# Eight rows of layer norm and router ahead of attention, the rest as tasks of a table over its steps

## The chip, the core and the metric

The kernel runs on one core of a Trainium2 chip. The metric is the time on the device in microseconds (us). The engines are named as the profile names them: PE (matmul, with PEld for its weight loads), DVE (VectorE), ACT (ScalarE), POOL (GpSimd) and SP, which here issues nearly all DMAs. Each has its own instruction stream, in order; they meet at semaphores.

## The reference

The input `x` has 16 rows of 512 tokens of 128 numbers. Each token is layer-normed; the result `xn` feeds two branches whose sum is added to `x`:

```python
xn = _layernorm(x, axis=-1)
# attention: 16 heads of 8, rope on q and k
qkv = (x @ Wqkv + bqkv).reshape(B, L, 3, H, Hd)
scores = jnp.einsum('bhqd,bhkd->bhqk', q, k) / math.sqrt(Hd)
probs = jax.nn.softmax(scores, axis=-1)
out = jnp.einsum('bhqk,bhkd->bhqd', probs, v)          # then @ Wout + bout
# experts: 16 of them; each takes the 32 best tokens of every row
router_logits = jax.nn.silu(hidden_states @ router_w1) @ router_w2
expert_probs = jax.nn.softmax(router_logits.transpose(0, 2, 1), axis=-1)
expert_weights, token_indices = jax.lax.top_k(expert_probs, cap)    # cap = 32
gate = jax.nn.silu(jnp.einsum('becd,edf->becf', expert_inputs, w1))
value = jnp.einsum('becd,edf->becf', expert_inputs, w2)
expert_out = jnp.einsum('becf,efd->becd', gate * value, w3)
x = x + attention(xn) + scatter_add(expert_out * expert_weights)
```

Attention of a row needs only that row. An expert needs its chosen tokens of all rows, so top-k over all rows stands ahead of the first expert. Top-k works on 128 partitions at a time: 8 rows of 16 experts each, so it is done in two halves, rows 0 to 7 and rows 8 to 15.

## The kernel before

**First phase.** For each row b of 16: SP loads x (L296); DVE computes the statistics (L803 to L817); POOL takes the power to -1/2 (L978) and applies it (L972, four instructions); PE transposes the row (L484), ACT copies it out (L690), PE multiplies it by the router's first weights (L490), ACT takes tanh (L695), DVE makes the hidden row (L796), and PE the 16 logits (L476), which ACT scales (L670) and sends to DRAM, from where they are loaded again with one row and expert per partition. The normed rows and their transposes also go to DRAM. Among the SP instructions stands one DMA that copies the whole input to the output (L360), onto which both branches are later added.

**Lead-in.** Attention of a row has 16 steps, one for 4 heads against 128 keys. Each step issues four pairs: a score product whose row maximum DVE takes (L527, then L836), for a step 12 steps ahead (`LEAD`), and the same scores again less that maximum (L540), which ACT turns into exponentials (L777). The score products for the maximum use three PSUM banks, so PE can be at most three of them ahead of DVE. Once a step PE also multiplies by V (L552, eight instructions as the profile counts them), so consecutive starts of L552 measure a step. Ahead of step 0 stand the 48 maxima of the first 12 steps, and on DVE the top-k: `next_eight` (L881 to L886) finds eight maxima, their indices, and removes them; four rounds per half, eight in all, and then `weights` (L891 to L896).

**Steps with tasks.** After step s of each row, `TASK_AT` puts at most one task on PE, in one PSUM bank (`misc`) which is handed on in turn: q, k and v of later rows (L505, L510), c0 and c1 (the maxima transposed, L517), xe, gate0, value0, gate1, value1, y0, y1 of one expert per row (L619, L626, L632), and o (attention's output, L560). Steps 0, 8 and 15 of a row have none. A gate's bank is given back only when ACT has taken tanh (L759) and DVE has multiplied (L934), so the task after a gate waits for both; other tasks give it back after one copy. ACT copies the V product out every fourth step (L731), and the next L552 waits for that.

**SP and POOL.** SP's DMAs stand in one order, with waits between them, among them eight small DMAs for each set of maxima (`move_cmax`, L400). POOL splits q and k of a row into three parts (`split_qk`), gathers the tokens of each expert, scales and adds expert outputs, and normalises.

## Time and profile before

| | us |
|---|---|
| median of 3 runs | 978.43 (976.45 to 979.96) |
| the profiled execution, its own time | 980.26 |
| its span in the profile | 978.5 |
| DVE's first maximum (L836) | 115.85 |
| attention's step 0 starts on PE | 157.36 |
| last product with V (L552) starts | 949.43 |

The span is the time from the first to the last instruction of the core. PE is busy for 831.8 us of it, DVE for 758.9, ACT for 670.1, POOL for 411.2. The mean granted TensorE clock is 0.928 of full speed. So the program has three parts: 157.4 us until attention begins, 792.1 us in which 256 steps run, and 29.1 us behind the last of them.

### The profile page before, as it was taken

To read this page: it belongs to the slowest core of one execution; us is meant where nothing else is said; L and a number is where in the kernel's file an instruction comes from. 1 tells how busy PE (TensorE), PEld (TensorE's weight loads), DVE (VectorE), ACT (ScalarE), POOL (GpSimd) and SP (SyncE) were. 2 spreads that over 40 slices of the span, in tenths; PEclk is the share of its full clock that TensorE was granted. 3 is DMA by queue.
4 is the path that set the end of the run, shared out by engine and by line. 5 is a ranking of instruction groups with operands and counts; after the bars stand their busy time and mean duration, and the time that the engine had idled before them with its cause. 6 is when DMAs were issued, how large, how long until landed. Compare 5 with 4: busy or idle time off the path is not lost.

```text
span 978.5 us, 15015 instructions
## 1 busy us (share of the span) xinstructions
PE 831.8 (85%) x5034; PEld 305.2 (31%) x5034; DVE 758.9 (78%) x1395; ACT 670.1 (68%) x1322; POOL 411.2 (42%) x379
## 2 busy tenths in 40 slices
PE   3656485999999999999999999999999999989880
PEld 1211131333333333333333333333333333333230
DVE  6625597888888889789898888897989898989400
ACT  1322103878888888778888777787888878878860
POOL 6967203233435353534444433435262625233132
PEclk9988655999999999899999899998999999999995
DMA  4598340334545454535454545363636363632222
GB/s 144 160 307 234 124 127 19 105 56 132 97 137 91 138 92 127 100 112 108 129 102 134 93 103 124 74 151 68 158 71 158 59 158 60 159 60 32 41 26 40
DMA packets 87567, 107.90 MB, mean 110 GB/s; under 512 B 16514, under 2 KB 60035, under 8 KB 84355
## 3 DMA queue, kind: packets, MB, share of 16 engines
q1 hardware_dynamic: 67266, 93.83, 35.1%
q0 software_dynamic: 19712, 12.59, 9.9%
q8 instruction: 40, 0.66, 0.3%
q10 hardware_dynamic: 512, 0.53, 0.2%
q14 instruction: 37, 0.30, 0.1%
HBM read 58.14 MB, written 51.90 MB: 112 GB/s over the span
## 4 chain that ended last, share of the span: by engine, by line
PE 54%; DVE 17%; ACT 11%; POOL 7%; issue 6%; DMA 3%; SPq 1%; ACTq 0%; POOLq 0%; DVEq 0%
PE psum L552 22%; PE psum L527 18%; DVE mx L836 12%; ACT probsT L777 6%; POOL probsT L972 5%; PE psum L626 4%; PE psum L505 3%; ACT oT L731 3%; DVE gated L934 2%; PE psum L540 2%; PE psum L632 2%; PE psum L560 2%; PE psum L510 2%; ACT th L759 2%; POOL rstd L978 2%
## 5 line engine op out<-in xcount | busy, mean ns | idle before, releaser
L836 DVE TENSOR_REDUCE mx<-psum 128x1 f32<-128x512 f32 x1024 | 645.6, 681 | 94.2 <-PE psum L527 87.6
L777 ACT ACTIVATE probsT<-psum 128x512 f32<-128x512 f32 x1024 | 563.6, 602 | 159.2 <-PE psum L540 157.0
L527 PE MATMUL psum<-k_stack,q_stack 24*128 24x512 f32 x1024 | 326.2, 519 | 23.5 <-DVE mx L836 20.7
L540 PE MATMUL psum<-q_stack,k_stack 26*128 26x512 f32 x1024 | 312.6, 504 | 2.0 <-ACT probsT L777 1.2
L552 PE MATMUL psum<-probsT,v_ones 128*32 128x512 f32 x2048 | 279.8, 618 | 16.1 <-ACT oT L731 16.0
L527 PEld LDWEIGHTS psum<-k_stack,q_stack 24*128 24x128 f32 x1024 | 129.8, 189 | 374.8 <-DVE mx L836 359.4
L540 PEld LDWEIGHTS psum<-q_stack,k_stack 26*128 26x128 f32 x1024 | 122.5, 184 | 18.0 <-ACT probsT L777 15.2
L1016 POOL DMA_INDIRECT out_dram<-ys,idx_all x64 | 101.4, 1585 | 19.2 <-issue 14.6
L1026 POOL TENSOR_TENSOR onorm<-num,rden_all 128x512 f32<-128x512 f32 x16 | 20.3, 1270 | 199.0 <-DMA rden_all<-rden_dram 199.0
L626 PE MATMUL psum<-xe,w 128*128 128x512 f32 x128 | 72.0, 645 | 10.1 <-DVE gated L934 8.0
L1004 POOL DMA_INDIRECT xg<-xn_rows,idx_all x64 | 62.5, 976 | 19.8 <-issue 19.8
L1030 POOL TENSOR_TENSOR att_sum<-att,bout_bv 128x512 f32<-128x512 f32 x16 | 20.3, 1268 | 117.8 <-ACT att L736 117.8
L552 PEld LDWEIGHTS psum<-probsT,v_ones 128*32 128x32 f32 x2048 | 42.4, 109 | 83.4 <-ACT probsT L777 54.9
L1010 POOL TENSOR_TENSOR ys<-y_raw,w_all 128x512 f32<-128x512 f32 x16 | 16.5, 1034 | 117.9 <-ACT y_raw L764 111.2
L505 PE MATMUL psum<-xT,wqk 128*128 128x512 f32 x60 | 42.0, 788 | 10.6 <-DMA xT<-xT_dram 9.8
L972 POOL TENSOR_SCALAR probsT<-probsT,mean,rstd 128x128 f32<-128x128 f32 x64 | 50.2, 798 | 1.7
L991 POOL TENSOR_TENSOR full<-raw,consts 128x512 f32<-128x512 f32 x32 | 40.4, 1284 | 19.0 <-ACT raw L658 18.6
L934 DVE SCALAR_TENSOR_TENSOR gated<-th,psum 128x512 f32<-128x512 f32 x32 | 22.0, 687 | 26.6 <-ACT th L759 26.6
L998 POOL TENSOR_TENSOR split<-full,split 128x512 fp32r<-128x512 f32 x32 | 39.9, 1265 | 0.0
L731 ACT COPY oT<-psum 128x512 f32<-128x512 f32 x64 | 37.9, 592 | 1.2 <-PE psum L552 1.2
L632 PE MATMUL psum<-w_sb,hT 128*128 128x128 f32 x256 | 37.1, 288 | 0.0
L484 PE MATMUL psum<-consts,probsT 128*128 128x128 f32 x64 | 12.1, 320 | 27.8 <-POOL probsT L972 27.8
(90 smaller groups left out, 521.8 us busy)
## 6 DMA issues: line engine op xcount, KB each, us to landing
stack_dram<-split SPq DMA_DIRECT2D x32, 512.0 KB, 4.1
q_stack<-stack_dram SPq DMA_DIRECT2D x64, 192.0 KB
k_stack<-stack_dram SPq DMA_DIRECT2D x64, 192.0 KB
stack_dram<-split SPq DMA_DIRECT2D x32, 256.0 KB, 5.0
o_dram<-oT SPq DMA_DIRECT2D x256, 18.0 KB
probsT<-in_L_attn_x_dram SPq DMA_DIRECT2D x16, 256.0 KB, 3.2
xn_rows<-probsT SPq DMA_DIRECT2D x16, 256.0 KB, 3.4
xT_dram<-xT SPq DMA_DIRECT2D x16, 256.0 KB, 2.1
```

Of the source, the lines that this page charges most:

```text
L505: nc.tensor.matmul(misc, wqk[:, n, :], xT_of(b), start=True, stop=True).then_inc(misc_done, 1)
L527: nc.tensor.matmul(psum[:, SM[n % 3], :], q_stack[rows, b % SLOTS, a, m * P:(m + 1) * P], k_stack[rows, b % SLOTS, a, :], start=True, stop ...
L540: nc.tensor.matmul(psum[:, ST[m % 3], :], k_stack[rows, b % SLOTS, a, i * P:(i + 1) * P], q_stack[rows, b % SLOTS, a, :], start=True, stop ...
L552: last = nc.tensor.matmul(psum[32 * j:32 * j + 32, PV, :], v_ones[:, b % 2, i, head(g, j)[2], :], probsT[:, 4 * (step % 3) + j, :], start= ...
L626: nc.tensor.matmul(misc, w12[:, par, n, f * P:(f + 1) * P], xe[:], start=True, stop=True).then_inc(misc_done, 1)
L632: last = nc.tensor.matmul(misc[:, t * P:(t + 1) * P], hT[:, f, t * P:(t + 1) * P], w3_sb[:, par, f, :], start=(f == 0), stop=(f == NF - 1))
L731: nc.scalar.copy(oT[:, g % 2], psum[:, PV, :]).then_inc(oT_made, 1)
L777: nc.scalar.activation(probsT[:, 4 * (step % 3) + j, :], psum[:, ST[m % 3], :], ACT.Exp, scale=SCALE).then_inc(exp_done, 1)
L836: nc.vector.tensor_reduce(mx[:, chunk % 2, at:at + 1], psum[:, SM[n % 3], :], AX_X, ALU.max).then_inc(max_done, 1)
L972: last = nc.gpsimd.tensor_scalar(xn[:, u, t, :], xt[:, u, t, :], mean[:, par, t:t + 1], rstd[:, par, t:t + 1], ALU.subtract, ALU.mult)
L1004: nc.gpsimd.indirect_dma_start(xg[:, b % 2, t, :], None, xn_rows, bass.IndirectOffsetOnAxis(ap=idx_all[:, b * T + t:b * T + t + 1], axis=0 ...
L1016: nc.gpsimd.indirect_dma_start(out_rows, bass.IndirectOffsetOnAxis(ap=idx_all[:, b * T + t:b * T + t + 1], axis=0), ys[:, t, :], None, com ...
```

## The change

Only rows 0 to 7 go through layer norm and router first (`FIRST_ROWS`). One table, `TASKS`, now gives PE's task after each step from -12 to 255, and every engine walks through the same steps. The 12 steps of the lead-in have tasks too. Rows 8 to 11 are normed and routed in tasks of steps -12 to -1, rows 12 to 15 in tasks of steps 5 to 14: x is the transposes of a row, h its hidden product, l the logits of four rows. Top-k is done by DVE at the ends of steps 3, 6, 9, 12 (first half) and 18, 20, 22, 24 (second half), the weights at 14 and 26, and the route task stands at step 29. The 112 expert tasks are spread evenly over the free steps from 32 to 247; they are no longer tied to a row of attention.

The layer norm of rows 0 to 7 is done by DVE, that of the others by POOL; the small statistics are done by POOL in groups of rows (`spread`: row 0, rows 1 to 3, and then four rows each), with nine instructions per group. The logits of four rows are four matmuls in four column tiles of one PSUM bank, and go to the top-k tile by SBUF-to-SBUF DMAs, not by way of DRAM. `move_cmax` issues two DMAs in place of eight. The tiles of x and xn no longer share memory with the exponentials; the setting of `k_stack` to one moved from DVE to POOL. The copy of the input to the output stands on SP behind the logits of row 7.

```diff
-PROLOGUE = ["bias", "q", "k", "v", "q1", "k1", "c", "route"]
-TASK_AT = {1: "q", 2: "k", 3: "v", 4: "c0", 5: "xe", 6: "gate0", 7: "value0", 9: "gate1", 10: "value1", 11: "o",
-           12: "c1", 13: "y0", 14: "y1"}
...
+FIRST_ROWS = 8
...
+LAST = 16 * NB
+FFN_FROM = 32
+FFN_TO = LAST - 8
+def schedule():
+    at = {}
+    for b in range(1, NB):
+        at[16 * (b - 2) + 1 if b > 1 else 1 - LEAD] = ("q", b)
+        at[16 * (b - 2) + 2 if b > 1 else 2 - LEAD] = ("k", b)
+        at[16 * (b - 1) + 3] = ("v", b)
+        at[16 * b + 11] = ("o", b - 1)
+    for chunk in range(2 * NB):
+        at[8 * chunk - 4] = ("c", chunk)
+    at[FFN_FROM - 3] = ("route", 0)
+    rows = [(name, b) for b in range(FIRST_ROWS, NB) for name in ("x", "h")]
+    for first in range(NB - 4, FIRST_ROWS - 1, -4):
+        rows.insert(2 * (first + 4 - FIRST_ROWS), ("l", first // 4))
+    free = [step for step in (*range(-LEAD, 0), *range(5, 16)) if step not in at]
+    at.update(zip(free, rows))
+    experts = [(name, e) for e in range(16) for name in ("xe", "gate0", "value0", "gate1", "value1", "y0", "y1")]
+    free = [step for step in range(FFN_FROM, FFN_TO) if step not in at]
+    for n, task in enumerate(experts):
+        at[free[n * len(free) // len(experts)]] = task
+    return at
...
-            def move_cmax(chunk, no):
+            def move_cmax(chunk):
                 b, half = divmod(chunk, 2)
-                sp.wait_ge(misc_free, no + 1)
-                for r in range(4):
-                    for part in range(2):
-                        row = QUARTER * r + SCORE_ROWS + part
-                        sp.dma_start(
-                            q_stack[row:row + 1, b % SLOTS, 2 * half:2 * half + 2, :].rearrange(
-                                "p a (m q) -> p (a m) q", m=KB).bitcast(F32),
-                            cmax[8 * r:8 * r + 8, chunk % 2, part, :]).then_inc(cmax_in[chunk % 2], DMA)
+                sp.wait_ge(misc_free, TASK_NO["c", chunk] + 1)
+                for part in range(2):
+                    sp.dma_start(
+                        q_stack[SCORE_ROWS + part::QUARTER, b % SLOTS, 2 * half:2 * half + 2, :].bitcast(F32),
+                        cmax[:, chunk % 2, part, :]).then_inc(cmax_in[chunk % 2], DMA)
...
+            for b in range(4):
+                store_xn(b)
+                load_x(b + 4)
+            store_parts(0)
+            for b in range(4, FIRST_ROWS):
+                store_xn(b)
+                store_xT(b)
+                load_x(b + 4)
+                if b == 4:
+                    fill_stacks(0)
+            move_logits(0)
+            move_logits(1)
+            sp.dma_start(out_rows, rows).then_inc(out_in, DMA)
+            for step in range(-LEAD, LAST):
+                b, at = divmod(step, 16)
+                name, no = TASKS.get(step - 1, (None, None))
+                if name == "c":
+                    move_cmax(no)
+                elif name == "x":
+                    store_xn(no)
+                    if no + 4 < B:
+                        load_x(no + 4)
+                elif name == "h":
+                    store_xT(no)
...
+            def logits(bank, g):
+                after(pe, rh_made, min(4 * g + 4, FIRST_ROWS))
+                for j in range(4):
+                    last = nc.tensor.matmul(psum[32 * j:32 * j + 32, bank, :], rw2_sb[:], rh[:, j, :], start=True,
+                                            stop=True)
+                return last
...
-            next_eight(0, 0)
-            hidden(B - 2, 0)
-            hidden(B - 1, 1)
-            next_eight(0, 1)
-            next_eight(0, 2)
-            next_eight(0, 3)
-            for t in range(LEAD):
-                for j in range(4):
-                    maximum(t, j)
-                if t == 7:
-                    low_part(TASK_NO[None, "c"], 0)
-            for r in range(CAP // 8):
-                next_eight(1, r)
-            assert steps[0] == 2 * TOP_STEPS
-            weights(0)
...
+            statistics(0)
+            fold_weights()
+            layer_norm(0)
...
+            for b in range(4, FIRST_ROWS):
+                statistics(b)
+            for b in range(4, FIRST_ROWS):
+                layer_norm(b)
+                hidden(b - 1, 2 + (b - 1) % 2).then_inc(rh_made, 1)
+            hidden(FIRST_ROWS - 1, 2 + (FIRST_ROWS - 1) % 2).then_inc(rh_made, 1)
+            for b in range(FIRST_ROWS, FIRST_ROWS + 4):
+                statistics(b)
...
+            for step in range(-LEAD, LAST):
+                for j in range(4):
+                    if step + LEAD < LAST:
+                        maximum(step + LEAD, j)
+                    if j == 0:
+                        task(step - 1)
+                    if j == 3 and step % 16 == 4 and step >= 16:
+                        invert_den(step // 16 - 1)
+                    if j == 2 and step in STATISTICS_AT:
+                        statistics(12 + STATISTICS_AT.index(step))
+                for t in range(2):
+                    if step in TOP_AT[t][0:4]:
+                        next_eight(t, TOP_AT[t].index(step))
+                    elif step == TOP_AT[t][4]:
+                        weights(t)
+                        assert steps[0] == (t + 1) * ROUTE_STEPS // 2
             invert_den(B - 1)
...
+            def spread(g):
+                pool.wait_ge(stats_made, end)
+                nc.gpsimd.tensor_tensor(mean_g, even[:, :, :, 1], odd[:, :, :, 1], ALU.add)
+                nc.gpsimd.tensor_tensor(apart_g, even[:, :, :, 1], odd[:, :, :, 1], ALU.subtract)
+                nc.gpsimd.tensor_tensor(var_eps_g, even[:, :, :, 2], odd[:, :, :, 2], ALU.add).then_inc(ln_step, 1)
+                pool.wait_ge(ln_step, done + 1)
...
+                nc.gpsimd.tensor_tensor(rstd_g, var_eps_g, minus_half[:, 0:end - first], ALU.pow).then_inc(ln_step, 1)
...
+            spread(0)
+            spread(1)
+            nc.gpsimd.memset(k_stack[:].bitcast(F32), 1.0).then_inc(ones_set, 1)
+            split_qk(0)
+            spread(2)
+            for step in range(-LEAD, LAST):
+                b, at = divmod(step, 16)
+                name, no = TASKS.get(step - 1, (None, None))
+                if step == -LEAD:
+                    spread(3)
+                    layer_norm(FIRST_ROWS)
+                elif step == 4 - LEAD:
+                    split_qk(1)
+                elif step == STATISTICS_AT[3] + 1:
+                    spread(4)
+                    layer_norm(12)
+                elif step == 0:
+                    pool.wait_ge(out_in, DMA)
+                if name == "h" and no not in (11, 15):
+                    layer_norm(no + 1)
+                elif name == "k" and no > 1:
+                    split_qk(no)
+                elif name == "route":
+                    gather(0)
+                    gather(1)
+                elif name == "xe" and no + 1 < E and no > 0:
+                    gather(no + 1)
+                elif name == "y1":
+                    add_expert(no)
+                elif name == "o":
+                    add_attention(no, TASK_NO["o", no])
+                if at == 7 and b > 0:
                     normalise(b - 1)
-                    add_attention(b - 1, TASK_NO[b, "o"])
...
+ROUTE_AT = (0, TOP_STEPS + 4)
+TOP_AT = ((3, 6, 9, 12, 14), (18, 20, 22, 24, 26))
```

The first place is DVE in the first phase. Before, each row of x has its statistics and the hidden row of an earlier one (the pattern, once):

```order
L803 BN_STATS stats<-probsT 128x6 [waits x_in1]
L803 BN_STATS stats<-probsT 128x6 x3
L808 TENSOR_TENSOR mean<-stats 128x4 [waits xn_made,ln_step]
L809 TENSOR_TENSOR apart<-stats 128x4
L810 TENSOR_TENSOR var_eps<-stats 128x4
L812 TENSOR_SCALAR mean<-mean 128x4 [waits ln_step]
L813 SCALAR_TENSOR_TENSOR apart<-apart 128x4
L814 TENSOR_SCALAR var_in<-var_eps 128x4
L817 TENSOR_TENSOR var_eps<-var_in,apart 128x4 [waits ln_step]
L796 SCALAR_TENSOR_TENSOR rh<-rt,psum 128x512 [waits lg_done,rt_made]
```

Now four rows' statistics stand together, and then a norm and a hidden row in turn:

```order
L818 TENSOR_SCALAR xn<-xt,mean,rstd 128x128 [waits xT_done,xn_out0,ln_step]
L818 TENSOR_SCALAR xn<-xt,mean,rstd 128x128 x3
L802 SCALAR_TENSOR_TENSOR rh<-rt,psum 128x512 [waits rt_made]
L818 TENSOR_SCALAR xn<-xt,mean,rstd 128x128 [waits xT_done,xn_out1,ln_step]
L818 TENSOR_SCALAR xn<-xt,mean,rstd 128x128 x3
L802 SCALAR_TENSOR_TENSOR rh<-rt,psum 128x512 [waits lg_done,rt_made]
L818 TENSOR_SCALAR xn<-xt,mean,rstd 128x128 [waits xT_done,xn_out2,ln_step]
L818 TENSOR_SCALAR xn<-xt,mean,rstd 128x128 x3
```

The seven small operations left DVE and the norm came to it (four instructions, L818), so that each norm now stands behind the hidden row of the row before it.

The second place is PE in the lead-in, from the last logits on. Before:

```order
L476 MATMUL psum<-rh,rw_sb 16x512 [waits lg_made,rh_made] x2
L505 MATMUL psum<-xT,wqk 128x512 [waits misc_free,xT_in1]
L505 MATMUL psum<-xT,wqk 128x512 [waits misc_free]
L527 MATMUL psum<-k_stack,q_stack 128x512 [waits stacks_in0]
L527 MATMUL psum<-k_stack,q_stack 128x512 x2
L527 MATMUL psum<-k_stack,q_stack 128x512 [waits max_done] x29
L517 MATMUL psum<-consts,mx 32x128 [waits misc_free,max_done]
L527 MATMUL psum<-k_stack,q_stack 128x512 [waits max_done] x16
L598 MATMUL psum<-consts,route_in 32x128 [waits misc_free,route_step]
```

Now, from the end of step -12:

```order
L600 MATMUL psum<-consts,xn 128x128 [waits misc_free,xn_made]
L600 MATMUL psum<-consts,xn 128x128 x3
L525 MATMUL psum<-k_stack,q_stack 128x512 [waits max_done] x4
L501 MATMUL psum<-xT,wqk 128x512 [waits misc_free,xT_made]
L525 MATMUL psum<-k_stack,q_stack 128x512 [waits max_done] x4
L501 MATMUL psum<-xT,wqk 128x512 [waits misc_free]
L525 MATMUL psum<-k_stack,q_stack 128x512 [waits max_done] x4
L604 MATMUL psum<-xT_row,rw_sb 128x512 [waits misc_free]
L525 MATMUL psum<-k_stack,q_stack 128x512 [waits max_done] x4
L600 MATMUL psum<-consts,xn 128x128 [waits misc_free,xn_made]
L600 MATMUL psum<-consts,xn 128x128 x3
```

The 48 score products stood nearly alone. Now a task stands behind each four: L600 is x, L501 are q and k, L604 is h. An x waits for the normed row.

The third place is top-k on DVE. Before, the maxima of the lead-in are followed by a whole half (these are its first rows):

```order
L836 TENSOR_REDUCE mx<-psum 128x1 [waits sm_done] x31
L841 SCALAR_TENSOR_TENSOR cmax<-psum,cmax 32x128 [waits chi_made]
L836 TENSOR_REDUCE mx<-psum 128x1 [waits sm_done] x16
L881 MAX vals<-router 128x8 [waits lg_in1]
L883 TENSOR_SCALAR rmax<-vals 128x1 [waits route_step]
L884 MAX_INDEX idx<-vals,router 128x8 [waits route_step]
L886 MATCH_REPLACE left<-vals,router 128x512 [waits route_step]
L881 MAX vals<-left 128x8 [waits route_step]
L884 MAX_INDEX idx<-vals,left 128x8 [waits route_step]
```

Now, from the end of step 3 on, with L839 the row maxima and L802 the hidden row of row 12:

```order
L866 MAX vals<-router 128x8 [waits lg_in0]
L868 TENSOR_SCALAR rmax<-vals 128x1 [waits route_step]
L869 MAX_INDEX idx<-vals,router 128x8 [waits route_step]
L871 MATCH_REPLACE left<-vals,router 128x512 [waits route_step]
L839 TENSOR_REDUCE mx<-psum 128x1 [waits sm_done,route_step]
L839 TENSOR_REDUCE mx<-psum 128x1 [waits sm_done] x4
L844 SCALAR_TENSOR_TENSOR cmax<-psum,cmax 32x128 [waits chi_made]
L839 TENSOR_REDUCE mx<-psum 128x1 [waits sm_done] x7
L866 MAX vals<-left 128x8
L869 MAX_INDEX idx<-vals,left 128x8 [waits route_step]
L871 MATCH_REPLACE left<-vals,left 128x512 [waits route_step]
L839 TENSOR_REDUCE mx<-psum 128x1 [waits sm_done,route_step]
```

Each round of three or four long instructions now stands between maxima, which PE's score products wait for.

## Rows read from the trace of the kernel before

**Rows 1.** the page: busy time, TensorE clock by slice, the chain by engine.

```profile
PE 831.8 (85%) x5034; PEld 305.2 (31%) x5034; DVE 758.9 (78%) x1395; ACT 670.1 (68%) x1322; POOL 411.2 (42%) x379
...
PEclk9988655999999999899999899998999999999995
...
PE 54%; DVE 17%; ACT 11%; POOL 7%; issue 6%; DMA 3%; SPq 1%; ACTq 0%; POOLq 0%; DVEq 0%
```

**Rows 2.** windows: us, busy time (count) of each engine, PEclk, DMA share, GB/s.

```profile
58.80:75.20 16.40, 4.97 (x16) 1.54 (x14) 0.48 (x2) 3.55 (x7) 7.24 (x9) 0.82 0.90 286
...
115.85:157.36 41.51, 27.57 (x50) 12.69 (x50) 38.90 (x76) 2.40 (x9) 4.80 (x5) 0.50 0.33 93
...
157.36:169.70 12.34, 11.18 (x37) 3.71 (x36) 8.83 (x20) 7.30 (x13) 7.68 (x11) 0.50 0.12 33
...
302.20:350.69 48.49, 45.61 (x306) 16.91 (x307) 43.30 (x72) 39.87 (x80) 21.34 (x18) 1.00 0.50 115
...
549.33:600.58 51.25, 48.66 (x306) 17.38 (x307) 43.32 (x72) 39.91 (x80) 21.31 (x18) 0.93 0.47 108
...
949.43:978.50 29.07, 3.14 (x16) 1.94 (x16) 0.55 (x1) 1.17 (x2) 9.87 (x7) 0.57 0.26 41
```

**Rows 3.** timeline, first rows: start us, length us, engine, line, out<-in, count [idle before].

```profile
16.00 2.08 PE L490 MATMUL psum<-xT,rw_sb 128*128 128x512 f32 x2 [1.16 <-ACT xT L690]
...
17.79 1.03 POOL L978 TENSOR_TENSOR rstd<-var_eps,minus_half 128x4 f32<-128x4 f32 x1
...
20.05 0.86 DVE L803 BATCH_NORM_STATS2 stats<-probsT 128x6 f32<-128x128 f32 x4
...
24.84 0.67 PE L484 MATMUL psum<-consts,probsT 128*128 128x128 f32 x4
...
26.40 1.12 PE L490 MATMUL psum<-xT,rw_sb 128*128 128x512 f32 x2
...
27.43 3.12 POOL L972 TENSOR_SCALAR probsT<-probsT,mean,rstd 128x128 f32<-128x128 f32 x4
...
27.57 0.60 ACT L695 ACTIVATE rt<-psum 128x512 f32<-128x512 f32 x1 [1.43 <-PE psum L490]
...
28.20 0.69 DVE L796 SCALAR_TENSOR_TENSOR rh<-rt,psum 128x512 f32<-128x512 f32 x1 [0.90 <-ACT rt L695]
```

**Rows 4.** timeline: the copy of the whole input to the output, and VectorE after it.

```profile
54.83 1.21 SPq L360 DMA_DIRECT2D out_dram<-in_L_attn_x_dram  x1
...
75.20 0.87 DVE L803 BATCH_NORM_STATS2 stats<-probsT 128x6 f32<-128x128 f32 x4 [15.92 <-DMA probsT<-in_L_attn_x_dram]
```

**Rows 5.** timeline of VectorE: row maxima ahead of attention, and one top-k round to the next.

```profile
115.85 19.21 DVE L836 TENSOR_REDUCE mx<-psum 128x1 f32<-128x512 f32 x32 [11.76 <-PE psum L527]
...
148.33 0.69 DVE L881 MAX8 vals<-left 128x8 f32<-128x512 f32 x1
...
150.65 0.69 DVE L881 MAX8 vals<-left 128x8 f32<-128x512 f32 x1
```

**Rows 6.** timeline of PE: starts of the products with V (L552), one per step.

```profile
307.84 1.06 PE L552 MATMUL psum<-probsT,v_ones 128*32 128x512 f32 x8
...
310.54 1.06 PE L552 MATMUL psum<-probsT,v_ones 128*32 128x512 f32 x8
...
313.81 1.06 PE L552 MATMUL psum<-probsT,v_ones 128*32 128x512 f32 x8 [0.27 <-ACT oT L731]
...
316.73 1.07 PE L552 MATMUL psum<-probsT,v_ones 128*32 128x512 f32 x8
...
328.58 1.06 PE L552 MATMUL psum<-probsT,v_ones 128*32 128x512 f32 x8
...
332.21 1.06 PE L552 MATMUL psum<-probsT,v_ones 128*32 128x512 f32 x8
...
557.86 1.94 PE L552 MATMUL psum<-probsT,v_ones 128*32 128x512 f32 x8
...
563.18 1.58 PE L552 MATMUL psum<-probsT,v_ones 128*32 128x512 f32 x8
```

717 lines of the change are left out of this document (335 added, 382 removed).

## The prediction

> **What bounds the kernel now.** I read the page first. PE is busy for 85% of the span and leads the chain with 54%, DVE follows with 17%, and the clock line has its low digits in the first quarter [rows 1]. The windows then show three parts. In attention a row takes 48.49 us at full clock, with PE busy for 45.6 and DVE for 43.3 of it [rows 2]: PE is the bound there and DVE is close behind. Ahead of attention, 41.5 us are DVE's (38.9 busy), with PE at half clock (1.2 GHz), and 16.4 us in which DVE does almost nothing while the DMA queues move 286 GB/s [rows 2]. That is the copy of the input to the output, issued at 54.83; the next row reaches DVE 20.4 us later [rows 4]. Behind attention stand 29.1 us that the change leaves alone [rows 2]. So 157.4 us pass before step 0. That is where the change works.
>
> The starts of L552 give the price of a step: 2.70 us plain (310.54 - 307.84), 2.92 with a k task (316.73 - 313.81), so 0.22 for a task, 3.63 for the step whose task follows a gate (332.21 - 328.58), so 0.93; 5.32 where the clock was at half (563.18 - 557.86) [rows 6].
>
> **Time to step 0.** First the eight rows. Today POOL sets the pace: 1.03 + 3.12 us and small gaps, 4.2 per row [rows 3]. The norm on DVE costs about 0.7 for its four instructions (not in the trace; four statistics of the same size take 0.86, POOL's 3.12 is the other end). But DVE now puts a hidden row between two norms, and PE transposes row b before it multiplies row b-1. That makes a closed loop per row: norm 0.7, transposes 0.7, matmul until tanh 1.17, tanh until hidden 0.63, hidden 0.69, all [rows 3], together 4.0 with a signal. So the norm on the faster engine does not make the row faster.
> - Row 0's transposes, then q, k, v, each with its copy, one after another in one bank at half clock (2.08 us a matmul, 0.6 a copy [rows 3]): until 22.4.
> - One loop without its norm, 3.3, and six whole ones, 24: 49.7.
> - The statistics of rows 4 to 7 (4 x 0.87) and the spread on POOL. A power over 4 numbers takes 1.03; over 16 it is between 1.0 and 4.1, and with eight small operations I take 3.3. Sum 6.8: 56.5.
> - Hidden row 7, 2.5, and the statistics of rows 8 to 11, 3.5: 62.5. PE stands idle in these gaps; 2 more for half clock afterwards: 64.5.
>
> Then the lead-in. Its 48 maxima take 0.600 each (19.21 / 32) [rows 5]: 28.8. Added to it:
> - Row 8's x waits for spread and norm on POOL, 3.3 + 3.1 behind the last statistics; PE is there some 2 us earlier than that chain: 4.5 of wait. Score products, maxima and all later tasks queue behind it.
> - The copy to the output is issued at about 61.5. The load of row 12 stands behind it on SP. With the 20.4 us of [rows 4] it lands at 82, and DVE wants it after 15 maxima, at 76: 6 of wait, in which the maxima and so PE stand too. So the copy's stall comes back, shorter.
> - Statistics 3 x 0.87 = 2.6, hidden rows 4 x 0.69 = 2.8.
> - Ten tasks on a PE at half clock, where a 512-column matmul takes 2.08: between 0 and 20; most lie beside maxima, I take 7.3.
>
> Sum 64.5 + 28.8 + 4.5 + 6 + 2.6 + 2.8 + 7.3 = 116.5 against 157.4: **-40.9**. With waits hidden it is 100, with tasks exposed and a power that grows with its elements 130.
>
> **Steps 0 to 31.** A round of top-k is 2.32 us (150.65 - 148.33) [rows 5]; eight make 18.6, the two sets of weights an estimated 1.0 each: 20.6 on DVE between maxima. Today one half hides beside the first phase. PE can be three score products ahead, no more. A row leaves DVE 48.49 - 43.30 = 5.2 idle [rows 2], 7.8 in 24 steps. At best some slack of the other tasks helps too: 9; nothing absorbed: 20.6. I take **+14**.
>
> Rows 12 to 15: each h is followed by another task, as a gate is: 4 x 0.93, and nine tasks at 0.2: **+5.3**. They replace nothing, for the 112 expert tasks run later, all of them. 15 of those lose a place where a step waits for the copy of the V product anyway (+3.3), eight gates gain an empty step behind them (-5.7); I leave both out.
>
> Route to the first expert: DVE's copies, a gather on POOL, its landing, in three steps of 2.7. Before, five steps and more lay between. No row prices it; between 0 and 6, I take **+4**.
>
> The clock: 12.3 us at half clock at the start of attention [rows 2] I keep. Each stall of 2 us lowers PE's work, and plain steps stand at 21 to 26. A row that had a fall of the clock took 51.25 instead of 48.49, so 2.8 [rows 2]. Four falls: **+11**, between 3 and 25. The Trainium skill has this case in "TensorE: Matmul & The Clock Gate", section "A second HAM failure mode: psum-queue depth-cycling": a kernel that waits for PSUM banks between groups of matmuls idles in small pieces, and its clock goes up and down. By that rule the stalls of top-k count twice. If it held for the whole of these steps, the sum would be that of the second rival.
>
> **Steps 32 to 247.** The falls of the clock in later rows, three of 2.8 and one of 4.6 by the same comparison of rows, came in the stretch of steps 15 and 0, where no task stands. Now no two of these steps are empty together, and `move_cmax` is two issues instead of eight. I take all of it away: **-12.9**, the other bound being 0. POOL has an expert's sums and gathers every 41 us instead of 48; it is busy 21.3 us of a row [rows 2], which leaves room. If it were late, y0 would wait for its tile, and all of PE's tasks behind it.
>
> **Sum.** 978.5 - 40.9 + 14 + 5.3 + 11 + 4 - 12.9 = 959.0 of span. The execution's own time was 1.8 above its span and 1.8 above the median of the runs, so the time expected is **959**.
>
> **Rivals.**
> - The early part runs as the table means it: POOL's norm and the copy hide beside maxima, DVE's slack takes in half of top-k, the clock falls twice. Step 0 at 100, top-k 9, clock 5: 978.5 - 57.4 + 9 + 5.3 + 5 + 2 - 12.9 = 930. For it speaks that the lead-in has 28.8 us of DVE work to hide things beside; against it that x of row 8 stands in its very first step. Chance 0.20.
> - Slower: the clock stays at half from step 3 to 30. Before, it stayed there for the whole stretch in which PE was paced by DVE [rows 2], and top-k brings that back. 28 steps at 5.32 instead of 3.03 are +64; top-k, waits and falls (34) hide in them: 959 + 30 = 989. It is slower than before when more than (19.5 + 34.3) / 2.3 = 23 of these 28 steps run at half clock. Against it: with V products and tasks PE is full at half clock, and the clock rose 12 us into attention. Chance 0.14.
> - The falls of the clock in the later rows remain (+12.9): they hang on something else than the empty steps. 972. Chance 0.16.
> - Bookkeeping eats it: the early part gains 25, top-k costs 20.6: about 981 with falls kept, no change. Chance 0.06.
>
> The forecast has 0.44. 0.3% is what a measurement of this kernel tells from no change, 3 us. Faster are the forecast, the first and third rival: 0.80. Within 0.3%: 0.06. Slower: 0.14. The range for 8 in 10 is 930 to 990; the likeliest case alone has 945 to 972.
>
> **What would show it.** In the profile of the changed kernel: DVE's first maximum near 64 and step 0 near 116; the four-instruction norm on DVE near 0.7 and each of the eight rows near 4.0; PE waiting for row 8's norm; an idle DVE waiting for row 12 at 76 to 82. Each round of top-k should be followed by an L525 that waited about 1.7 for DVE. The windows from step 32 on should show 48.5 us per 16 steps and clock 1.00. Wrong it would be if the clock line shows half clock through steps 3 to 30, if POOL's experts hold up y0, or if the rows behind step 32 take over 50 us.

## The result, and the profile after

The changed kernel is slower: 990.23 us, the median of four runs (988.0 to 991.31), against 977.52 for the kernel before beside it (976.45 to 979.96). The ratio estimated from the runs is 1.0102, with a 95% interval of 1.0065 to 1.0139 (the two medians divide to 1.013). The forecast was 959, with a range up to 990, so the time lies at the range's upper end, just outside it, and the sign is wrong.

The profiled execution took 988.0 us with a span of 986.2; before it was 980.26 and 978.5. The page of the changed kernel, the lines that answer to [rows 1]:

```profile
PE 845.0 (86%) x5034; PEld 309.9 (31%) x5034; DVE 751.4 (76%) x1315; ACT 666.2 (68%) x1309; POOL 395.5 (40%) x373
...
PEclk9985568975899999899899999999999999999955
...
PE 66%; DVE 14%; ACT 9%; issue 4%; POOL 3%; DMA 2%; SPq 0%; ACTq 0%; POOLq 0%; DVEq 0%
```

PE executes the same number of instructions but is busy 13.2 us longer, and the mean granted clock is 0.899 instead of 0.928. Its share of the chain rose from 54% to 66%, and the clock line ends on two digits of 5.

The span can be cut at four places that both kernels have: the start of the first product with V (L552), that of step 32, that of step 240 and the last product with V. Windows of the changed kernel (us, busy time and count of PE, PEld, DVE, ACT, POOL, then granted clock, DMA share, GB/s); the first two are the lead-in from DVE's first maximum to the first L540, and from there to the first L552:

```profile
72.43:127.26 54.83, 37.93 (x82) 13.79 (x82) 34.48 (x66) 6.37 (x11) 23.26 (x31) 0.52 0.65 195
127.26:135.46 8.20, 7.48 (x27) 3.21 (x23) 5.65 (x12) 4.74 (x9) 4.17 (x9) 0.50 0.08 17
135.46:256.84 121.38, 107.31 (x554) 34.37 (x550) 97.94 (x183) 79.02 (x156) 32.59 (x36) 0.76 0.35 93
256.84:902.15 645.31, 608.64 (x4038) 226.80 (x4037) 568.19 (x932) 523.43 (x1036) 290.34 (x244) 0.98 0.48 109
902.15:957.20 55.05, 47.99 (x247) 15.28 (x245) 13.16 (x22) 37.64 (x74) 15.93 (x11) 0.79 0.22 32
957.20:986.20 29.00, 3.85 (x20) 2.12 (x16) 0.55 (x1) 1.17 (x2) 3.82 (x3) 0.56 0.19 32
```

And of the kernel before, the same three stages of attention:

```profile
165.58:259.37 93.79, 88.00 (x574) 31.65 (x570) 81.18 (x133) 74.97 (x149) 32.83 (x31) 0.97 0.40 100
259.37:902.56 643.19, 604.97 (x3977) 221.60 (x3975) 562.92 (x924) 517.79 (x1026) 271.37 (x229) 0.98 0.47 107
902.56:949.43 46.87, 41.97 (x251) 14.39 (x249) 13.53 (x23) 37.96 (x75) 11.27 (x9) 1.00 0.19 32
```

Against the prediction (all in us of span):

| stretch | before | after | change | predicted |
|---|---|---|---|---|
| start to first L552 | 165.58 | 135.46 | -30.1 | -40.9 |
| steps 2 to 32 | 93.79 | 121.38 | +27.6 | +34.3 |
| steps 32 to 240 | 643.19 | 645.31 | +2.1 | -12.9 |
| step 240 to last L552 | 46.87 | 55.05 | +8.2 | 0 |
| behind it | 29.07 | 29.00 | -0.1 | 0 |

The four misses, +10.8, -6.7, +15.0 and +8.2, add up to the 27 us between 959.0 and 986.2. So the early part did shorten, and the top-k steps cost a little less than forecast. What turned the sign stands behind step 32, where I had booked a gain.

Two theories came out of this. The first is for the steps from 32 on: a step without a task on PE (a hole, below) lets the granted clock fall. The changed kernel has 25 of them between steps 32 and 240, all single (41, 48, 57, 64 and so on), and eight of the nine steps from 247. The kernel before has more of them between 32 and 240, 41, and four falls there, so the number of holes alone can't be the cause. What speaks for the theory is where the falls begin. Those of the changed kernel begin at about 310, 340, 412, 477 and 651 us, which by the starts of L552 is in steps 48, 58, 81, 101 and 158; steps 48, 57, 80, 101 and 157 have no task. The four of the kernel before begin in steps 80, 128, 144 and 160, which have none either. The first fall (us, then as above):

```profile
309.00:310.00 1.00, 0.89 (x8) 0.39 (x10) 1.00 (x3) 0.70 (x2) 0.69 (x2) 0.85 0.47 32
310.00:311.00 1.00, 1.00 (x8) 0.00 (x0) 1.00 (x2) 0.49 (x1) 0.87 (x1) 0.50 0.29 34
```

The rival is that the falls come from elsewhere. The second is for the front: DVE's norms are slow beside POOL's memset, and the closed loop of the first eight rows runs at half clock. The runs of a kernel lie 10 to 25 us apart in what follows, so the traces carry most of the reading; medians are over all runs, and ratios leave out runs more than 1.5% above the fastest of their kernel.

### The profile page after: what moved, and what is told of

The parts are those of the page before. It is cut to its first block, busy times and chain, and to the rows that moved or that the text cites. A ratio compares the mean times of both kernels' runs of the same rounds, so it can differ in the third digit from the quotient of the medians.

```text
span 986.2 us, 14682 instructions
## 1 busy us (share of the span) xinstructions
PE 845.0 (86%) x5034; PEld 309.9 (31%) x5034; DVE 751.4 (76%) x1315; ACT 666.2 (68%) x1309; POOL 395.5 (40%) x373
## 4 chain that ended last, share of the span: by engine, by line
PE 66%; DVE 14%; ACT 9%; issue 4%; POOL 3%; DMA 2%; SPq 0%; ACTq 0%; POOLq 0%; DVEq 0%
PE psum L552 23%; PE psum L525 21%; DVE mx L839 6%; PE psum L625 6%; ACT probsT L774 5%; PE psum L631 3%; PE psum L501 2%; DVE gated L907 2%; PE psum L560 2%; ACT oT L723 2%; PE psum L540 2%; ACT th L759 2%; PE psum L506 2%; DVE xn L818 2%; PE psum L477 1%
## 5 line engine op out<-in xcount | busy, mean ns | idle before, releaser
L839 DVE TENSOR_REDUCE mx<-psum 128x1 f32<-128x512 f32 x1024 | 648.1, 682 | 108.3 <-PE psum L525 99.2
L540 PE MATMUL psum<-q_stack,k_stack 26*128 26x512 f32 x1024 | 320.3, 521 | 4.3 <-ACT probsT L774 4.0
L552 PE MATMUL psum<-probsT,v_ones 128*32 128x512 f32 x2048 | 294.1, 648 | 13.8 <-ACT oT L723 12.8
L525 PEld LDWEIGHTS psum<-k_stack,q_stack 24*128 24x128 f32 x1024 | 126.9, 193 | 402.6 <-DVE mx L839 376.7
L540 PEld LDWEIGHTS psum<-q_stack,k_stack 26*128 26x128 f32 x1024 | 125.0, 190 | 23.2 <-ACT probsT L774 15.5
L1036 POOL DMA_INDIRECT out_dram<-xt,idx_all x64 | 101.2, 1581 | 19.4 <-issue 14.6
L552 PEld LDWEIGHTS psum<-probsT,v_ones 128*32 128x32 f32 x2048 | 43.0, 111 | 83.9 <-ACT probsT L774 52.5
L1049 POOL TENSOR_TENSOR att_sum<-att,bout_bv 128x512 f32<-128x512 f32 x16 | 20.3, 1271 | 91.5 <-ACT att L728 76.5
L1030 POOL TENSOR_TENSOR xt<-xt,w_all 128x512 f32<-128x512 f32 x16 | 16.6, 1039 | 98.3 <-ACT xt L764 90.8
L501 PE MATMUL psum<-xT,wqk 128*128 128x512 f32 x64 | 42.8, 755 | 2.6 <-DVE gated L907 1.1
L850 DVE RECIPROCAL rden<-den 128x64 f32<-128x64 f32 x16 | 8.7, 543 | 45.4 <-DMA den<-o_dram 45.4
L631 PE MATMUL psum<-w_sb,xt 128*128 128x128 f32 x256 | 38.8, 297 | 0.0
L631 PEld LDWEIGHTS psum<-w_sb,xt 128*128 128x128 f32 x256 | 32.5, 199 | 8.0 <-issue 5.3
L560 PE MATMUL psum<-wo,onorm 128*128 128x128 f32 x128 | 21.2, 316 | 15.5 <-POOL onorm L1044 14.4
```

The costliest lines, as they stand in the source:

```text
L501: nc.tensor.matmul(misc, wqk[:, n, :], xT[:, b % 4], start=True, stop=True).then_inc(misc_done, 1)
L525: nc.tensor.matmul(psum[:, SM[n % 3], :], q_stack[rows, b % SLOTS, a, m * P:(m + 1) * P], k_stack[rows, b % SLOTS, a, :], start=True, stop ...
L540: nc.tensor.matmul(psum[:, ST[m % 3], :], k_stack[rows, b % SLOTS, a, i * P:(i + 1) * P], q_stack[rows, b % SLOTS, a, :], start=True, stop ...
L552: last = nc.tensor.matmul(psum[32 * j:32 * j + 32, PV, :], v_ones[:, b % 2, i, head(g, j)[2], :], probsT[:, 4 * (step % 3) + j, :], start= ...
L631: last = nc.tensor.matmul(misc[:, t * P:(t + 1) * P], hT[:, f, t * P:(t + 1) * P], w3_sb[:, b % 2, f, :], start=(f == 0), stop=(f == NF - 1))
L839: nc.vector.tensor_reduce(mx[:, chunk % 2, at:at + 1], psum[:, SM[n % 3], :], AX_X, ALU.max).then_inc(max_done, 1)
```

## Experiments

### The memset back on DVE

DVE's norms in the changed kernel, start and length in us (idle time before them in brackets), and POOL beside them:

```profile
8.48 1.10 DVE L818 TENSOR_SCALAR xn<-xt,mean,rstd 128x128 f32<-128x128 f32 x4
...
16.39 7.69 DVE L818 TENSOR_SCALAR xn<-xt,mean,rstd 128x128 f32<-128x128 f32 x4 [4.23 <-POOL rstd L980]
27.63 0.69 DVE L802 SCALAR_TENSOR_TENSOR rh<-rt,psum 128x512 f32<-128x512 f32 x1 [3.54 <-ACT rt L676]
28.23 1.11 DVE L818 TENSOR_SCALAR xn<-xt,mean,rstd 128x128 f32<-128x128 f32 x4
32.89 0.69 DVE L802 SCALAR_TENSOR_TENSOR rh<-rt,psum 128x512 f32<-128x512 f32 x1 [3.54 <-ACT rt L676]
...
16.30 5.22 POOL L1058 MEMSET k_stack<- 128x6144 f32 x1
21.48 2.52 POOL L1001 TENSOR_TENSOR full<-raw,consts 128x512 f32<-128x512 f32 x2
```

Four instructions that take 1.10 elsewhere took 7.69, and they ended at 24.08, when POOL's memset and its two products `full` were through. One by one, two began beside the memset, took 5.21 and 5.02 us and ended right behind it; the other two took 1.3 each, as long as a product.

```diff
+            nc.vector.memset(k_stack[:].bitcast(F32), 1.0).then_inc(ones_set, 1)   # DVE, behind the bqk copy
-            nc.gpsimd.memset(k_stack[:].bitcast(F32), 1.0).then_inc(ones_set, 1)
```

> The changed kernel with one instruction moved: the memset that fills k_stack with ones stands on DVE again (behind the bqk copy, where DVE idles from 12.17 to 16.39) instead of on POOL. In the trace of the changed kernel DVE's four instructions of row 1's norm took 7.69 us, from 16.39, beside that memset on POOL (5.22 us); row 0's and row 2's took 1.10. Theory (the memset on POOL slows DVE's norm of row 1 while both run): the norm of row 1 takes about 1.1 us again, DVE's first maximum comes 5 to 6 us earlier (about 67 instead of 72.43), and the time falls by about 5.5 us, to some 984 to 985. Rival 1 (the 7.69 us are the norm's own, a late operand, whatever POOL does): the norm stays at 7 to 8 us behind the memset and the first maximum comes 0 to 1 us later, time 990 to 991. Rival 2 (it is cured there, but the stretch up to the first maximum waits for something else): the norm takes 1.1 us and the time stays within 2 us of 990.

Measured: 991.83 us, ratio to the kernel before 1.0158 (1.0102 to 1.0215), no gain. The trace of this run:

```profile
13.62 5.18 DVE L922 MEMSET k_stack<- 128x6144 f32 x1 [1.23 <-issue]
18.72 2.56 DVE L818 TENSOR_SCALAR xn<-xt,mean,rstd 128x128 f32<-128x128 f32 x4
...
18.58 1.51 POOL L1002 TENSOR_TENSOR full<-raw,consts 128x512 f32<-128x512 f32 x1 [0.78 <-ACT raw L656]
...
70.11 2.46 DVE L839 TENSOR_REDUCE mx<-psum 128x1 f32<-128x512 f32 x4
```

The norm is down to 2.56, not 1.1: POOL's second `full` still ran from 18.58 to 20.09 beside it, and one of the four took 1.37; two more took 0.63 each beside POOL's two casts of 0.61. The memset on DVE costs 2.3 us of start, so the first maximum comes 2.3 us earlier instead of 5 to 6. Steps 2 to 32 took 124.90 us in this execution, 3.5 more than in the changed kernel, which swallows it. The mechanism holds for the norm. The time is that of rival 2, but neither the theory's 1.1 us nor its 5 to 6 us came.

### The first phase with an open loop

```diff
-                hidden(b - 1, 2 + (b - 1) % 2).then_inc(rh_made, 1)
+                hidden(b - 2, 2 + (b - 2) % 2).then_inc(rh_made, 1)     # rows 6 and 7 behind the loop
```

> The changed kernel with one change of order on DVE in the first phase: behind the norm of row b stands the hidden layer (L802) of row b - 2 instead of row b - 1, and those of rows 6 and 7 stand at the end. In the trace of the changed kernel a row of the loop took 5.26 us at half clock, in a closed ring: norm on DVE, four transposes on PE, copy on ACT, matmul on PE, tanh on ACT, hidden on DVE, next norm. Theory (the ring through two engines sets the pace): rows come every 3.1 to 3.6 us, DVE's first maximum comes 8 to 14 us earlier than 72.43, the lead-in's ring is unchanged, and the time falls by 7 to 13 us, to 977 to 983. Rival 1 (PE at half clock or ACT sets the pace by its own work): rows come every 4.7 to 5.3 us and the time stays within 3 us of 990. Rival 2 (the first maximum comes early but the first stretch is then held by the stacks' or POOL's work for row 8): the lead-in grows by what the first phase gives, 986 to 991.

Measured: 978.93 us, 1.0012 (0.9966 to 1.0059). Its DVE rows:

```profile
16.48 11.26 DVE L818 TENSOR_SCALAR xn<-xt,mean,rstd 128x128 f32<-128x128 f32 x8 [4.21 <-POOL rstd L982]
...
41.86 1.10 DVE L818 TENSOR_SCALAR xn<-xt,mean,rstd 128x128 f32<-128x128 f32 x4
44.89 0.69 DVE L802 SCALAR_TENSOR_TENSOR rh<-rt,psum 128x512 f32<-128x512 f32 x1 [1.92 <-ACT rt L676]
45.49 1.11 DVE L818 TENSOR_SCALAR xn<-xt,mean,rstd 128x128 f32<-128x128 f32 x4
...
64.19 2.46 DVE L839 TENSOR_REDUCE mx<-psum 128x1 f32<-128x512 f32 x4
```

A row now takes 3.6 us (45.49 - 41.86) where the closed loop took 5.26 (32.89 - 27.63). The first maximum comes 8.2 us earlier, at the low end of the expectation, because a new wait took part of it: PE waited 6.25 us for ACT's copy L671, which by the code may only write xT_row again once the DMA behind it has read it. The lead-in stayed at 54.8 us (64.19 to the first L540 at 119.01), so all 8.2 reach step 0. The theory holds.

### The experts' tasks up to step 254

```diff
-FFN_TO = LAST - 8
+FFN_TO = LAST - 1
```

> The changed kernel with the 112 expert tasks spread over all steps from 32 to 254 (FFN_TO = LAST - 1) instead of up to 247. In the trace of the changed kernel, steps 247 to 255 hold one task only, the granted clock is half from 932.3 to 956.2, and step 240 to the last matmul with v_ones takes 55.05 us against 46.87 before. Theory (the nine steps nearly without a task let the clock fall): the clock stays full to about 950, the stretch takes 47 to 49 us again and the time falls by 6 to 8 us, to 982 to 984. Rival (the clock falls there for another reason, or the experts' last output rows now end behind the attention): the stretch gets shorter by 2 us at most, or the end behind the last matmul with v_ones grows from 29.0 us by as much as is won: 988 to 992.

Measured: 986.89 us (974.67 to 991.79), 1.0074 (1.0023 to 1.0126), not the 982 to 984 of the theory and hardly apart from the changed kernel's 1.0102. The windows from step 32, from an execution of 991.79 us:

```profile
259.67:911.39 651.72, 613.18 (x4015) 226.21 (x4013) 568.23 (x931) 522.52 (x1034) 287.39 (x242) 0.97 0.48 108
911.39:961.51 50.12, 47.16 (x270) 16.69 (x268) 14.24 (x24) 38.69 (x77) 14.33 (x11) 0.93 0.19 30
```

The end is 4.9 us shorter, so the gap at the end was a cause: it took 50.1 here and 50.4 in the version without fill below, against 53.2 to 56.5 in the five traces of versions with the old end. The same 112 tasks over seven steps more leave five more holes between steps 32 and 240, and that stretch went from 645.3 to 651.7. But the second trace of the changed kernel, below, has 651.0 for it, so this run does not show that the five holes cost anything.

### A matmul in every step without a task

```diff
                 if name is None:
+                    if step >= FFN_FROM:
+                        pe.wait_ge(misc_free, 4 + sum(at < step for at in TASKS))
+                        nc.tensor.matmul(misc, rw1_sb[:], emb, start=True, stop=True)
                     return
```

> The changed kernel with one matmul more (128x128 by 128x512, its result unused) in each step from 32 on that has no task: 34 of them, 25 up to step 241 and the rest in steps 247 to 255. The trace of the changed kernel has five stretches at half clock between steps 32 and 240, each beginning at or behind a step without a task (about steps 48, 57, 80, 101, 157), and one from 932.3 to 956.2. Theory (steps without a task are what lets the clock fall): the clock is full from step 32 to about 950, the rows of 16 steps take 48.3 to 48.8 us each instead of up to 52.7, step 32 to 240 takes 632 instead of 645.3 and step 240 to the end 8 us less: 968 to 973. Rival 1 (the falls come from elsewhere and only happen to stand there): as many falls, plus 34 matmuls of 0.65 us of which most are hidden: 990 to 1000. Rival 2 (only the long gap at the end hangs on the tasks): 981 to 984.

Measured: 973.63 us, 0.9988 (0.994 to 1.0035). Windows of steps 2 to 32, 32 to 240 and 240 to the last L552:

```profile
134.51:255.69 121.18, 106.52 (x554) 34.40 (x550) 98.11 (x184) 79.13 (x156) 33.96 (x37) 0.77 0.35 94
255.69:895.07 639.38, 616.24 (x4088) 228.31 (x4087) 569.43 (x931) 523.96 (x1036) 288.57 (x243) 0.99 0.49 110
895.07:943.60 48.53, 46.58 (x257) 15.37 (x254) 13.16 (x22) 37.98 (x74) 15.92 (x11) 1.00 0.26 36
```

Thirty-four matmuls that nobody needs made the kernel 16.6 us faster than its 990.2 (by the ratios, 1.0102 and, in a later comparison, 1.0150 against 0.9988, it is 11 to 16). PE executes more and ends earlier, for the clock is full from 264 us to the last product with V. Only the first row behind step 32 still began at half clock (51.87 us for its 16 steps). It comes right behind steps 21 to 31, nearly all of them without a task. So the next run fills those too:

```diff
-                    if step >= FFN_FROM:
+                    if step >= 0:
```

> As the run with a matmul in every step without a task from 32 on, but with one also in the eleven such steps from 0 to 31 (0, 15, 16, 21 to 26, 30, 31). In the trace of that run steps 2 to 32 took 121.2 us, as in the changed kernel, and the first rows behind step 32 still had 51.87 and 49.94 us for 16 steps. Theory (as behind step 32, a step without a task lets the clock fall, and steps 21 to 31 are nearly all such): step 2 to 32 takes 108 to 115 us, the two rows behind it about 49 each, time 962 to 969 against 973.6. Rival 1 (the clock falls there because PE waits for DVE's maxima and top-k, so a matmul more changes nothing or is exposed): 120 to 128 us, time 972 to 981. Rival 2 (the clock rises but DVE's top-k is the bound of these steps): 116 to 120 us, time 969 to 973.

Measured: 969.13 us, 0.9938 (0.9903 to 0.9972).

```profile
134.28:246.47 112.19, 100.88 (x574) 32.31 (x571) 97.90 (x183) 78.52 (x155) 31.77 (x35) 0.90 0.37 101
246.47:882.95 636.48, 612.45 (x4091) 226.98 (x4087) 569.52 (x931) 524.17 (x1036) 290.21 (x244) 1.00 0.48 111
882.95:931.45 48.50, 46.53 (x258) 15.34 (x254) 13.17 (x22) 37.97 (x74) 15.94 (x11) 1.00 0.25 36
```

Steps 2 to 32 went from 121.2 to 112.2 us at a clock of 0.90 instead of 0.77, and the falls behind step 32 are gone altogether: the first row there takes 49.01. The second takes 49.93 as before (49.94), at full clock, so that length is no fall. The theory holds for the stretch, and with it my first one: with every hole filled no fall is left between step 32 and the last product. Between steps 32 and 240 the five traces with this schedule and empty holes have 643.7 to 651.0 us, this one 636.5. No run puts the same matmuls into steps that have a task, so that more work on PE anywhere would have done the same is not excluded; the places where the falls begin speak against it. The trace gained 13 us on the run before it, the median 4.5. I use the median for the time, and it lies at the theory's upper end.

### The same matmul in the kernel before

If the holes let the clock fall in either kernel, filling them must show the change itself, without its clock.

```diff
                 if (b, name) not in TASK_NO:
+                    pe.wait_ge(misc_free, max(done) + 1)      # done: the tasks issued so far
+                    nc.tensor.matmul(misc, rw1_sb[:], emb, start=True, stop=True)
                     return
```

> The kernel before with one matmul more (128x128 by 128x512, its result unused) in each step without a task: steps 0, 8, 10 and 15 of a row of 16, some 65 in all. Its trace has four stretches at half clock (405.2, 555.4, 606.6 and 657.8 us), each of which makes a row 51.2 to 52.6 us long instead of 48.5. Theory (a step without a task lets the clock fall in either kernel): the falls go, some 11 us, and as much in the first rows, where the clock is half from time to time too; time 962 to 969. Rival 1 (the kernel before falls for another reason, or each extra matmul is exposed): 976 to 990. What it gives sets what the change itself is worth where the clock does not fall: the changed kernel with the same matmuls in all steps without a task took 969.13 us.

Measured: 978.95 us, 1.0072 (1.0044 to 1.0101): slightly slower. (The steps without a task are 0, 8 and 15 of a row and seven in the first and the last two rows, 55 in all, fewer than the expectation says.)

```profile
168.68:261.38 92.70, 89.18 (x587) 31.92 (x583) 81.57 (x133) 75.05 (x148) 31.80 (x29) 0.99 0.42 101
261.38:897.95 636.57, 614.26 (x4060) 223.16 (x4057) 566.07 (x923) 520.39 (x1025) 271.42 (x229) 1.00 0.48 108
897.95:945.96 48.01, 46.04 (x260) 15.43 (x256) 13.81 (x22) 38.56 (x75) 10.86 (x9) 1.00 0.20 31
```

The falls go here too, and every row takes 48.97 us. But a row without a fall took 48.49 [rows 2], so three matmuls cost 0.48, and over 16 rows this eats most of what the falls had cost. The stretch from step 32 on gained 6.6 us, the last 16 steps lost 1.1, and the first L552 stands 3.1 later (168.68 against 165.58). The theory's mechanism holds and its time does not. The unfilled kernel before was measured between 965.82 us (granted clock 0.942) and 981.3 (0.923) beside it, which fits with more falls in some of its runs and fewer in others.

With the holes filled in both, 0.9938 against 1.0072, the change is worth some 1.3%, 13 us. That is the worth beside a fill which itself costs time, with 55 matmuls in the kernel before and 45 in the changed one; against the kernel before as it stands, the filled changed kernel wins 0.6%. The fill took 0.7% from the kernel before and gave the changed one 1.6 to 2.1% (from 1.0102 and 1.0150 to 0.9938); that difference of 2.3 to 2.8% is larger than the loss of 1.0 to 1.5%.

Holes are not enough by themselves, though. In the unfilled kernel before, steps 239 to 243 have no task, five in a row, and the clock stayed full there:

```profile
899.85:913.87 14.02, 11.48 (x82) 3.61 (x78) 12.33 (x20) 11.19 (x23) 7.39 (x5) 1.00 0.30 37
```

So falls begin at holes, and filling the holes removes them, but which hole lets the clock fall is open.

### Two matmuls more in each lead-in step

```diff
+                    if step < 0 and j % 2:
+                        nc.tensor.matmul(psum[:, ST[0], :], rw1_sb[:], emb, start=True, stop=True)
```

> As the run with a matmul in every step without a task from 32 on, with two matmuls more (128x128 by 128x512, unused) in each of the twelve lead-in steps -12 to -1, where the granted clock is half from 72.1 to 137 us and a step with a task takes 4.3 us. At half clock such a matmul takes 0.98 us, at full clock 0.5 to 0.65. Theory (the lead-in's scores use 24 rows of the array and leave PE's clock low; full-size matmuls raise it): the clock is full for at least half of the lead-in, a step takes 4.0 to 4.6 us in spite of the two matmuls, and the time is 970 to 976. Rival (it stays at half clock): twelve steps by 2 x 0.98 us, less the slack of up to 0.8 us a step behind DVE: 12 to 24 us more, 986 to 998.

Measured: 988.69 us, 1.0036 (0.9956 to 1.0116). Nine of the twelve runs took 986.9 to 991.5 us, some 15 more than without the matmuls, and three took 972.6 to 977.0. The trace is of an execution of 991.54. Its lead-in, and steps 2 to 32:

```profile
70.77:151.59 80.82, 74.56 (x130) 24.88 (x131) 35.61 (x66) 6.37 (x11) 23.21 (x31) 0.54 0.43 132
159.48:275.87 116.39, 102.56 (x555) 33.16 (x551) 97.60 (x183) 78.73 (x156) 32.54 (x36) 0.80 0.36 97
```

From DVE's first maximum at 70.77 to the first L540 at 151.59 the lead-in took 80.8 us instead of 54.8, 1.08 for each of the 24 matmuls. A matmul of this size is two instructions and takes 2.08 us at half clock (the expectation's 0.98 is one of the two), so about half of it was exposed. PE was busy for 74.56 of the 80.82 us, and the clock stayed at 0.54: here more work on PE did not raise it. The rival holds for this execution. Some of the loss came back behind the lead-in, where steps 2 to 32 took 116.4 us instead of 121.2. Two of the three short runs lie in the theory's 970 to 976; no trace shows what their lead-in did.

### The top-k rounds left out

Rounds 1 to 3 of both halves are replaced by copies of 128x8 and 128x1.

```diff
+                if r > 0:
+                    chain(nc.vector.tensor_copy(vals[:, t, 8 * r:8 * r + 8], vals[:, t, 0:8]))
+                    chain(nc.vector.tensor_copy(idx[:, t, 8 * r:8 * r + 8], idx[:, t, 0:8]))
...
+                    return
```

> The changed kernel with rounds 1 to 3 of both top-k halves left out (cheap copies of 128x8 and 128x1 stand in their place, and the row indices come from a constant, so that the routing is not the reference's). A round of maximum, index and replacement took 2.32 us on DVE in the trace of the kernel before, where nothing ran beside it; in the changed kernel six such rounds and two first ones stand in steps 3 to 26, and from step 2 to step 32 it took 121.4 us against 93.8 before. The prediction put 14 us of that on the top-k as a whole. Theory (DVE is what these steps wait for, so a round costs its length there): six rounds of about 2.3 us less their copies of 0.3 us each go, step 2 to 32 takes 108 to 112 us, time 977 to 982. Rival 1 (these steps are long because PE runs at half clock, and DVE has room beside it): step 2 to 32 takes 118 to 121 us, time 987 to 991. Rival 2 (with DVE free the clock rises in these steps too): step 2 to 32 takes 100 to 106 us, time 970 to 976.

Measured: 991.08 us, 1.0156 (1.0092 to 1.0221), no gain. Its own profiled execution took 978.18:

```profile
133.61:246.56 112.95, 102.52 (x554) 33.37 (x550) 89.30 (x174) 78.67 (x156) 32.87 (x36) 0.80 0.37 100
246.56:892.91 646.35, 609.53 (x4038) 226.49 (x4036) 567.94 (x931) 523.52 (x1036) 290.68 (x245) 0.98 0.47 109
```

Steps 2 to 32 are 8.4 us shorter with DVE busy 8.6 less, so a round costs there what it keeps DVE busy, 1.4 us net of the copies, and nothing doubles. That agrees with the theory for the stretch (108 to 112 expected). That the median shows nothing of it is not settled. Five of the six runs took 982 to 993 us, four of them at a lower mean clock than the profiled one (0.872 to 0.878 against 0.891), and no trace shows where those fell.

### The changed kernel again

> The changed kernel itself once more, beside the others on one chip, since the runs of one kernel now lay 10 to 25 us apart. Theory (the number of falls to half clock differs from run to run, so the time scatters with the granted clock): times from 982 to 996 with a median of 988 to 992, the shorter ones at a higher granted clock. Rival (it is a matter of the chip): its times agree within 3 us as in the first comparison, around 990.

Measured: 988.13 us (984.8 to 995.95), 1.0150 (1.0092 to 1.0208). The scatter goes with the clock: 984.8 and 987.46 us came with a mean granted clock of 0.896 and 0.900, 995.95 with 0.876. The rival fell. From its trace, steps 32 to 240 and the end:

```profile
254.40:905.38 650.98, 615.63 (x4038) 227.85 (x4036) 568.49 (x931) 523.64 (x1036) 288.95 (x243) 0.97 0.47 108
905.38:958.54 53.16, 46.57 (x239) 15.04 (x235) 13.17 (x22) 36.45 (x72) 15.93 (x11) 0.81 0.22 33
```

The same kernel took 5.7 us more between steps 32 and 240 than in its first trace, so a difference of that size between two traces shows nothing. The end is mostly at half clock again. The falls in between begin at other places than before, about 290, 410, 676, 700, 802 and 874 us, in steps 42, 80, 167, 174, 206 and 230: again each in a step without a task or right behind one (41, 80, 166, 173, 206, 229).

### All of it together

Four edits to the changed kernel at once beside the fill: the open loop; the memset on DVE in two parts, each in a gap of DVE's; the experts up to step 254; and rows 8 to 15 three steps later, so that POOL's norm of row 8 has maxima to hide behind.

```diff
-    free = [step for step in (*range(-LEAD, 0), *range(5, 16)) if step not in at]
+    free = [step for step in (*range(3 - LEAD, 0), *range(5, 16)) if step not in at]
...
+            nc.vector.memset(k_stack[:, 0:2].bitcast(F32), 1.0).then_inc(ones_set, 1)
...
+            nc.vector.memset(k_stack[:, 2].bitcast(F32), 1.0).then_inc(ones_set, 1)
```

With the fill from step 32 on:

> A version with several changes to the changed kernel at once: the extra matmul in every step without a task from 32 on; the experts' tasks spread up to step 254; hidden layers two rows behind the norms in the first phase; the memset of k_stack on DVE in two parts (slots 0 and 1 behind the bqk copy, slot 2 behind the statistics of rows 4 to 7, where DVE waited 5.16 us for POOL); and rows 8 to 15 starting at step -9 instead of -12, so that POOL's norm of row 8 has three steps of maxima beside it. Theory: the last two alone give 5 (norm of row 1: 7.69 to 1.1 us, less 1.7 of memset) and 6 to 7 us (PE's wait of 7.9 us for row 8's norm), the pipeline 8 to 10, the extra matmuls 16, with nothing lost by their being together: 950 to 957 us. Rival 1 (what goes up front is given back as PE waits for a DMA: in the run with the pipeline PE waited 6.25 us for the copy of xT_row behind the store of row 5, and rows 12 to 15 now come later against the top-k of the second half): 958 to 966. Rival 2 (the later rows meet the top-k and the half clock in steps 5 to 15): 967 to 976.

Measured: 949.53 us (six runs from 945.88 to 952.62, one of 982.88), 0.9732 (0.9677 to 0.9786), just below the theory's 950 to 957. Without any fill:

> The version with all changes at once, without any extra matmul (what is left: hidden layers two rows behind the norms, the memset in two parts on DVE, rows 8 to 15 from step -9 on, experts up to step 254). Theory (falls in the steps without a task cost 16 to 21 us in any version): 962 to 970. Rival 1 (with the experts spread to step 254 there are more steps without a task between 32 and 240, which gives back what the end wins; the run with that alone had 986.9): 968 to 974. Rival 2 (most of the 40 us that the version with all changes won came from the front, and the falls cost little there): 950 to 958.

Measured: 963.91 us, 0.9889 (0.9839 to 0.9938), as the theory says. With the fill from step 0 on:

> The version with all changes at once, with the extra matmul in the steps without a task from step 0 on (there it stood from step 32 on, and the median was 949.5 us). By itself this took the changed kernel from 973.6 to 969.1 us and steps 2 to 32 from 121.2 to 112.2 us. Theory (steps 21 to 31 have no task here either and fall to half clock): step 2 to 32 takes 105 to 112 us, time 941 to 946. Rival (with rows 8 to 15 moved to later steps, only steps 16 and 21 to 26 are left without a task, and what falls there is the top-k's doing): 947 to 951.

Measured: **945.45 us** (944.7 to 946.74), 0.9706 (0.9658 to 0.9754), which beats both kernels. First the windows of the version without fill, then those of the one with it, each from the first L552:

```profile
112.05:233.06 121.01, 106.83 (x563) 34.06 (x559) 97.65 (x183) 79.27 (x157) 35.41 (x39) 0.78 0.35 94
233.06:883.90 650.84, 611.82 (x4015) 225.51 (x4013) 568.45 (x931) 522.24 (x1034) 287.44 (x242) 0.97 0.47 108
883.89:934.25 50.36, 46.96 (x269) 16.86 (x267) 14.25 (x24) 38.60 (x77) 14.30 (x11) 0.93 0.19 30
```

```profile
59.09:103.37 44.28, 37.44 (x74) 14.45 (x75) 33.81 (x65) 5.77 (x10) 23.17 (x31) 0.50 0.78 241
113.13:231.11 117.98, 106.95 (x581) 33.62 (x577) 97.77 (x183) 79.35 (x156) 35.61 (x39) 0.85 0.36 97
231.11:868.16 637.05, 612.33 (x4076) 225.10 (x4072) 569.60 (x930) 522.84 (x1033) 287.30 (x242) 1.00 0.48 110
868.16:915.95 47.79, 46.20 (x270) 16.86 (x268) 14.25 (x24) 39.02 (x77) 14.75 (x11) 1.00 0.21 33
```

The two differ by 44 unused matmuls and, timed side by side, 18.5 us. Nearly all of it, 16.4, lies behind step 32 (650.84 and 50.36 against 637.05 and 47.79). Steps 2 to 32 gained only 3.0 (121.01 to 117.98, at a clock of 0.85), where the same fill had given 9.0 before: the time met the theory, the stretch did not come to its 105 to 112. What holds the clock down there in spite of the fill is open; the top-k, as the rival has it, is one candidate. In the front the lead-in fell from 54.8 to 44.3 us, mainly since PE no longer waits 7.3 us for row 8's norm, and the first L552 is 22.3 us earlier than in the changed kernel. The six runs of the filled version lie 2 us apart, those of the unfilled one 3.3.

## Why the prediction was wrong

**"The falls of the clock in later rows" (-12.9): wrong, and it is the step that turned the sign.** I read from [rows 6] and the windows that the clock fell around steps 15 and 0, where two steps without a task stand side by side, and concluded that holes apart would do no harm: "Now no two of these steps are empty together." The sentence was false for the end. The schedule leaves steps 247 to 250 and 252 to 255 without a task, a thing to be had from the table of steps, and this cost 8.2 us (the experts up to 254 won back 4.9, the fill 6.5). And it was a wrong inference for the rest: a single hole can be enough in this kernel, and two or more together need not be. Five falls stood between steps 32 and 240 where before there were four. They make 10.6 of the 15.0 us by which I missed: the four rows that hold them took 205.9 us together, against 48.83 for each of the other nine. The other 4.4 are thirteen rows at 0.34 more than the 48.49 that I carried over, for a row without a fall is that much longer here. With all holes filled, that stretch is 8.8 us shorter (645.31 to 636.48), at clock 1.00, matmuls of the fill included. Why this kernel's clock falls at single holes, and that of the kernel before did not at its step 8 of any row or at steps 239 to 243, no run shows. My rival "the falls remain" had the right direction with 0.16, but it named neither the end nor the holes.

**"Time to step 0" (-40.9, measured -30.1): right in its mechanism, with three terms too short (the loop, the norm of row 1, the spread).**
- The loop of 4.0 per row measured 5.26. The links were right, but I had taken the transposes, 0.7, and the matmul, 1.17, from rows at full clock [rows 3]. PE ran at half clock until 55 us, so they were 0.9 and 1.96. The norm was 1.17 from start to start instead of 0.7. Opening the loop gave 8.2 us.
- The norm of row 1 took 7.69 us beside POOL. I had priced the moved memset at nothing, and no wait in the code points to it.
- The lead-in: I expected a wait of 4.5 for row 8's norm (measured 7.3), 6 for the load of row 12 (none: its statistics ran at 93.23, and DVE, slower than I had thought, came late enough), and 7.3 for tasks at half clock. All waits together made 17.8 predicted and 20.3 measured (54.83 - 34.48 of DVE's work), so the sum was nearly right by two errors against each other.
- The spread took 5.1 us for 3.3, the power over 16 numbers 2.93, within the bound of 1.0 to 4.1 but above what I took.

**Steps 0 to 31 (+34.3, measured +27.6): right in kind, 6.7 too high.** Six rounds of top-k left out gave 8.4, so eight are some 11 of the 14 I took. Filling the eleven holes gave 9.0 in these steps, close to the 11 for the clock, though the fill of ten holes gave 3.0 in the last version. The rival with half clock all through fell: the windows show 0.76, not 0.50. The rule cited beside it, in the Trainium skill, "TensorE: Matmul & The Clock Gate", section "A second HAM failure mode: psum-queue depth-cycling", says that small waits between groups of matmuls make the clock go up and down. The trace agrees in kind (0.76 in this stretch against 0.97 before), but the stretch does not double its stalls, 8.4 us for six rounds. What remains open is the other half. With the holes filled these steps still take 112.2 us, 19.5 more than the 92.7 of the kernel before with its holes filled. About 11 are the top-k's, and I have only the prediction's 5.3 and 4 for the tasks of rows 12 to 15 and for the route.

**The tail (29.1): right,** 29.00. POOL's experts did not hold up y0: between steps 32 and 240 nothing was found but the falls and the 0.34 a row.

The range was too narrow at the top for one reason: I gave the later rows a gain with a bound of 0, so "it becomes worse there" had no place in it.

## What to carry to other kernels

Where TensorE is the bound and its clock has fallen in single steps before, a schedule that spreads tasks evenly and leaves holes in between can lose more than the moved work saves: list the steps without a task, those at the end too, and price each place as a possible fall, not as slack. Where a step is thin, a matmul whose result nobody uses is a cheap test of it, and may be the cure. It is no sure one: it won 18.5 us in one version here, lost 0.7% in the kernel before, and in the lead-in it was half exposed and left the clock down. Before two traces are compared, it is worth having two of the same kernel. And read the length of a matmul from rows at the clock that its new place will have.

## What the runs showed of the hardware

- A norm on DVE (`tensor_scalar`, one SBUF source with two per-partition scalars, 128x128 in f32) waits for the instruction that POOL has under way: four that take 1.10 us alone took 7.69 beside a memset of 5.22 and two products of 128x512. In the run with the open loop eight took 11.26, beside the casts and the subtractions too, and ended at 27.74, with POOL's last subtraction at 27.66. Statistics and hidden rows showed nothing like it in these traces. The Trainium skill, "SBUF — State Buffer", section "Who interferes with whom", describes this as an exclusive lock on a pair of ports that DVE and GpSimd share, which holds for a whole instruction and blocks the other fully. The trace agrees: the norm ended at 24.08, with the last product at 24.00.
- An unused matmul of 128x128 by 128x512, two instructions, cost 0.16 us a piece in the kernel before's rows at full clock (0.48 for three), where PE had 2.9 us of slack a row (48.49 - 45.61, [rows 2]). It cost 1.08 of its 2.08 in a lead-in at half clock.
- More work on PE raised the clock in attention's thin steps (0.77 to 0.90 and 0.78 to 0.85 in steps 2 to 32, 0.98 to 1.00 behind them) and did not in the lead-in, where PE was busy for 92% of 80.8 us and the clock stayed at 0.54. Why the two differ is open.
